# First cross-attention's preparation as one program: inputs in parts, one variance for two norms, another order of the query tiles

**Profiler page.** How to read it: one execution, slowest core, us unless ns; L and a number is a source line. 1 busy time by engine, 2 the same in 40 slices (tenths; PEclk the granted TensorE clock), 3 DMA queues, 4 the chain that set the end, 5 groups by cost and what they waited for, 6 DMA issues and landing times. The chain is left out here.

```text
span 2929.1 us, 34847 instructions
## 1 busy us (share of the span) xinstructions
PE 2466.0 (84%) x11811; PEld 1388.3 (47%) x11811; DVE 2273.9 (78%) x3098; ACT 1855.2 (63%) x2579; POOL 851.9 (29%) x478
## 2 busy tenths in 40 slices
PE   6789999998799999999999999997345676555997
PEld 3356666664244444444444444443124565344675
DVE  3587777773799999999999999994669998465554
ACT  4355555554698898888889998885334554213443
POOL 1021212110444443444444444441001000301554
PEclk8989999999899999999999999998566776656999
DMA  1010000000100000000000000000000110200211
GB/s 56 1 33 15 19 15 15 19 4 11 69 0 0 37 0 37 0 36 0 37 0 36 0 27 10 0 1 11 0 20 22 36 34 10 90 22 28 75 60 43
DMA packets 25494, 68.10 MB, mean 23 GB/s; under 512 B 3128, under 2 KB 15224, under 8 KB 23928
## 3 DMA queue, kind: packets, MB, share of 16 engines
q1 hardware_dynamic: 25344, 66.23, 6.6%
HBM read 60.91 MB, written 5.31 MB: 23 GB/s over the span
## 5 line engine op out<-in xcount | busy, mean ns | idle before, releaser
L251 PE MATMUL a_ps<-a_x,a_w 128*128 128x512 f32 x1536 | 696.2, 598 | 25.2 <-DVE a_kf L599 12.9
L251 PEld LDWEIGHTS a_ps<-a_x,a_w 128*128 128x128 f32 x1536 | 291.7, 191 | 405.1 <-issue 367.9
L774 POOL TENSOR_TENSOR a_den<-a_qf,a_ksum 128x1024 f32<-128x1024 f32 x128 | 271.1, 2118 | 512.0 <-DVE a_qf L592 475.4
L777 POOL TENSOR_TENSOR a_num<-a_qf,a_kvsum 128x1024 f32<-128x1024 f32 x128 | 294.9, 2304 | 185.4 <-DVE a_kvsum L617 185.4
L2307 DVE TENSOR_REDUCE x_rn<-x_sqk 128x8 f32<-128x512 f32 x256 | 174.3, 681 | 106.6 <-ACT x_sqk L2231 102.4
L2231 ACT ACTIVATE x_sqk<-x_b_k 128x512 f32<-128x512 f32 x256 | 153.1, 598 | 157.2 <-PE x_b_k L2143 150.8
L262 PE MATMUL a_ps<-a_att,a_w 128*128 128x512 f32 x480 | 215.8, 592 | 0.0
L592 DVE SCALAR_TENSOR_TENSOR a_qf<-a_eq,a_qf 128x1024 f32<-128x1024 f32 x128 | 195.4, 1526 | 1.7
L2124 POOL TENSOR_TENSOR x_kn<-x_craw,x_w 128x256 f32<-128x256 f32 x64 | 47.0, 734 | 511.0 <-DVE x_craw L2296 489.3
L445 ACT ACTIVATE a_den<-a_den,consts 128x1024 f32<-128x1024 f32 x128 | 147.0, 1149 | 55.8 <-POOL a_den L774 55.8
L599 DVE SCALAR_TENSOR_TENSOR a_kf<-a_ek,a_ps 128x1024 f32<-128x1024 f32 x128 | 155.5, 1215 | 29.8 <-ACT a_ps L441 22.7
(11 more groups left out here) (399 smaller groups left out, 5380.8 us busy)
## 6 DMA issues: line engine op xcount, KB each, us to landing
a_w<-layers SPq DMA_DIRECT2D x8, 2577.0 KB, 9.4
x_craw<-ctx SPq DMA_DIRECT2D x32, 256.0 KB, 2.7
y_cx<-ctx_t SPq DMA_DIRECT2D x16, 512.0 KB, 3.5
m_wb<-m_scratch SPq DMA_DIRECT2D x16, 512.0 KB, 3.9
m_w<-experts SPq DMA_DIRECT2D x8, 544.0 KB, 4.9
x_w<-xattn_w SPq DMA_DIRECT2D x1, 2048.0 KB, 7.5
x_all<-x_t SPq DMA_DIRECT2D x1, 1024.0 KB, 5.0
t_scratch<-t_q_t SPq DMA_DIRECT2D x4, 256.0 KB, 3.7
```

The costliest lines, as they stand in the source:

```text
L251: last = nc.tensor.matmul(bank(tile, j), col(par, part * HK + u * P, P), x[:, t0:t0 + BANK], start=True, stop=True)
L774: nc.gpsimd.tensor_tensor(by_batch(den[:, b, :]), by_batch(qf[:, b, :]), bcast(ksum[:, b, :], S), ALU.mult).then_inc(d_ready, 1)
L777: nc.gpsimd.tensor_tensor(by_batch(num[:, b, :]), by_batch(qf[:, b, :]), bcast(kvsum[:, b, :], S), ALU.mult).then_inc(n_ready, 1)
```

**Old kernel.**

| what | value |
|---|---|
| time, median of 3 runs (lowest to highest) | 2918.47 us (2912.57 to 2923.48) |
| profiled execution: time, span | 2930.86 us, 2929.1 us |
| busy share of the span: PE, DVE, ACT, POOL | 84%, 78%, 63%, 29% |
| landing after issue: x (1024 KB), layer weights (2048 KB) | 5.0 us, 7.5 us |
| granted PE clock, 0 to 20, 20 to 40, 40 to 60, 60 to 80 us | 1.00, 0.68, 0.84, 0.96 |
| norm, 128x512: mean subtracted (DVE), Ln and Exp (ACT), multiplied (DVE) | 0.69, 0.68 and 0.63, 0.69 us |
| one query tile: square (ACT), sum (DVE), Ln and Exp (ACT), scale (DVE), keep (ACT) | 1.03, 1.21, 0.21 and 0.31, 1.23, 1.01 us |
| vector engine's scaling of tile 0 and of tile 15 starts at | 44.90 us, 125.04 us |

**Reference program.**

```python
x = x + _L0_xattn_ref(_layernorm(x), ctx, ctx, wq, wk, wv, wo, ...)   # x 64x32x128, ctx 64x257x128

def _L0_xattn_ref(Q, K, V, ...):
    Qn, Kn, Vn = (_layernorm(a, ln1_g, ln1_b) for a in (Q, K, V))     # EPS = 1e-05
    q, k, v = (_split_heads(a @ m, ...) for a, m in ((Qn, wq), (Kn, wk), (Vn, wv)))
    qn, kn = _l2norm(q), _l2norm(k)
    attn = einsum('bhqd,bhkd->bhqk', qn, kn)                          # no softmax
    out = einsum('bhqk,bhkd->bhqd', attn, v)
    x = Q + out @ wo + bo
    ...
```

**Modification.** The two blocks of the norms, the loading blocks and the block of the query tiles become one block. x is loaded in four parts, the weights in two on ACT's queue, and the first three pairs of context rows are loaded at the start. One mean and one variance v serve both norms: the first is (x - m) times 1/sqrt(v + 1e-5) (`exp_once`, `normalise_once`), and both together are (x - m) times 1/sqrt(v (1 + 1e-5) + 1e-10) (`exp_twice`, `normalise_twice`). The squares of the norm go from POOL to ACT. Each tile's square and sum are split into halves; ACT's order is square, root of the same tile, keep of the tile two before; the rest of the norms, the `wvo` product and the last row's work are placed among the tiles.

```diff
+            def _(sp):
+                sp.dma_start(consts["all"], entry["consts"]).then_inc(c_in, 16)
+                for p in range(parts):
+                    sp.dma_start(x_in[:, of(p)], entry["x"][:, of(p)]).then_inc(x_loaded[p], 16)
+                sp.dma_start(w[:, :], dram["xattn_w"][:, X_FIRST:X_FIRST + X_MLP]).then_inc(w_loaded, 16)
...
+                for j in range(3):
+                    sp.dma_start(craw[:, j, :, :]...).then_inc(c_loaded[j], 16)
...
-            layernorm_all(nc, ln_sems, ones, eps5, src, dst, banks, tmp)
...
             def _(pe):
...
+                for p in range(parts):
+                    mean(p)
+                for p in range(parts):
+                    var(p)
+                pe.wait_ge(wq_loaded, 16)
                 queries(0)
                 queries(1)
-                pe.wait_ge(wvo_kept, 2)
+                pe.wait_ge(wr_loaded, 16)
+                pe.wait_ge(ln_log, LOGS)
+                wvo_half(0)
                 for t in range(tiles):
                     if t + 2 < tiles:
                         queries(t + 2)
                     turn(t)
+                    if t == 0:
+                        wvo_half(1)
...
+                    if t == 14:
+                        own_scores(0)
...
             def _(act):
+                act.dma_start(w0[:, X_WQ:X_WVT], dram["xattn_w"][:, X_WQ:X_WVT]).then_inc(wq_loaded, 16)
+                act.dma_start(w0[:, X_WVT:X_FIRST], dram["xattn_w"][:, X_WVT:X_FIRST]).then_inc(wr_loaded, 16)
...
                 def square(t):
-                    act.wait_ge(q_ready, t + 1)
-                    wait_past(act, ss_ready, t - 1)
-                    nc.scalar.activation(sq[:, t % 2, :], q_ps[t % 2][:, :], ACT.Square).then_inc(q_squared, 1)
+                    for j in range(2):
+                        act.wait_ge(q_ready, 2 * t + j + 1)
+                        wait_past(act, ss_ready, 2 * (t - 2) + j + 1)
+                        nc.scalar.activation(sq[:, t % 2, j * BANK:(j + 1) * BANK], ..., ACT.Square).then_inc(q_squared, 1)
...
-                square(0)
-                for t in range(tiles):
-                    if t + 1 < tiles:
-                        square(t + 1)
+                for t in range(2, tiles):
+                    square(t)
                     rsqrt(t)
-                    if t:
-                        keep(t - 1)
+                    keep(t - 2)
+                    if t == 2:
+                        exp_twice(2)
+                        keep_wvo(1)
...
+                    if t == 5:
+                        exp_once(0)
...
             def _(dve):
+                for p in range(parts):
+                    centre(p)
+                normalise_twice(0)
+                norm(0)
+                normalise_twice(1)
+                scale(0)
...
 def context_loop(...)
-                for j in range(pairs):
-                    wait_past(sp, kn_scaled, 2 * (j - 2))
+                for j in range(3, pairs):
+                    sp.wait_ge(kn_scaled, 2 * (j - 2))
...
 def perceiver(...)
-                sp.dma_start(x[:, :], x_in).then_inc(x_loaded, 16)
-                sp.dma_start(c[:, :], const_dram).then_inc(x_loaded, 16)
-                sp.wait_ge(x_loaded, 32)
```

More of the change, by code:

```diff
@@ L1769, with q_phase @@
 Y_SLOTS = ((0, 1), (2, 0), (1, 2))
-def q_phase(nc, sem, x_in, consts, dram, w, w_loaded, vec, q_res, qn, wvo, wk_hi, wk_lo):
+def q_phase(nc, sem, x_in, consts, dram, entry, w, vec, q_res, qn, wvo, wk_hi, wk_lo, craw, c_loaded):
     with ExitStack() as inner:
@@ L1779, in q_phase @@
         ones, ident, eps5, back8 = consts["mean"], consts["ident"], consts["eps5"], consts["ln256"]
+        eps10 = consts["eps10"]
         banks = [inner.enter_context(nc.psum_tensor(f"x_pa{i}", [P, HALF], F32)) for i in range(4)]
@@ L1797, in q_phase, with of, ln_bank @@
         s_own = sbi("s_own", [P, 2, 2, BANK])
[L1799 to L1807, removed]
-            layernorm_all(nc, ln_sems, ones, eps5, src, dst, banks, tmp)
+        r1 = s_own[:, :, :, :].rearrange("p a b c -> p (a b c)")
+        parts, per = TOK // BANK, TOK // P // (TOK // BANK)
+        c_in, wq_loaded, wr_loaded, w_loaded, l_loaded = (sem(n) for n in ("c_in", "wq_loaded", "wr_loaded", "w_loaded", "l_loaded"))
+        x_loaded = tuple(sem(f"x_loaded{p}") for p in range(parts))
+        ln_mean, ln_centred, ln_squared, ln_var, ln_log, r12_done, ln_normed, xq_ready, r1_done = (sem(n) for n in (
+            "ln_mean", "ln_centred", "ln_squared", "ln_var", "ln_log", "r12_done", "ln_normed", "xq_ready", "r1_done"))
+        LOGS_0_1, LOGS = 4, 2 * parts
+        def of(p):
+            return slice(p * BANK, (p + 1) * BANK)
+        def ln_bank(p):
+            return (t_ps, m_ps)[p // 2][:, p % 2 * BANK:(p % 2 + 1) * BANK]
         tiles = TOK // P
-        (xq_ready, q_ready, q_squared, ss_ready, ss_kept, ss_log, rq_done, q_scaled, q_turned, qn_kept, wvo_ready, wvo_kept,
+        (q_ready, q_squared, ss_ready, ss_kept, ss_log, rq_done, q_scaled, q_turned, qn_kept, q_kept, wvo_ready, wvo_kept,
          wk_high, wk_low) = (sem(n) for n in (
-            "xq_ready", "q_ready", "q_squared", "ss_ready", "ss_kept", "ss_log", "rq_done", "q_scaled", "q_turned", "qn_kept",
+            "q_ready", "q_squared", "ss_ready", "ss_kept", "ss_log", "rq_done", "q_scaled", "q_turned", "qn_kept", "q_kept",
             "wvo_ready", "wvo_kept", "wk_high", "wk_low"))
@@ L1820, in q_phase @@
         with nc.Block() as block:
+            @block.sync
+            def _(sp):
[3 more added lines that the diff above has]
+                sp.dma_start(w[:, :], dram["xattn_w"][:, X_FIRST:X_FIRST + X_MLP]).then_inc(w_loaded, 16)
+                sp.dma_start(ctl[:, :], dram["ctx"][:, CTX - 1, :]).then_inc(l_loaded, 16)
+                for j in range(3):
+                    sp.dma_start(craw[:, j, :, :].rearrange("p (b i) d -> p b i d", i=CT),
+                                 dram["ctx"][2 * j:2 * j + 2, 0:CT * P, :].rearrange("b (p i) d -> p b i d", i=CT)
+                                 ).then_inc(c_loaded[j], 16)
             @block.gpsimd
@@ L1827, in _, with mean, var, wvo_half @@
             def _(pe):
+                def mean(p):
+                    pe.wait_ge(x_loaded[p], 16)
+                    nc.tensor.matmul(ln_bank(p), ones[:, :], x_in[:, of(p)], start=True, stop=True).then_inc(ln_mean, 1)
+                def var(p):
+                    pe.wait_ge(ln_squared, p + 1)
+                    nc.tensor.matmul(ln_bank(p), ones[:, :], tmp[:, of(p)], start=True, stop=True).then_inc(ln_var, 1)
                 def queries(t):
-                    pe.wait_ge(xq_ready, 1 + t // 8)
+                    pe.wait_ge(xq_ready, 1 + t // per)
                     wait_past(pe, q_scaled, t - 1)
                     for j in range(2):
-                        last = nc.tensor.matmul(q_ps[t % 2][:, j * BANK:(j + 1) * BANK], xq[:, t * P:(t + 1) * P],
-                                                w0[:, X_WQ + j * BANK:X_WQ + (j + 1) * BANK], start=True, stop=True)
-                    last.then_inc(q_ready, 1)
+                        nc.tensor.matmul(q_ps[t % 2][:, j * BANK:(j + 1) * BANK], xq[:, t * P:(t + 1) * P],
+                                         w0[:, X_WQ + j * BANK:X_WQ + (j + 1) * BANK], start=True, stop=True).then_inc(q_ready, 1)
+                def wvo_half(i):
+                    wait_past(pe, wvo_kept, i)
+                    r = slice(XDH * i, XDH * (i + 1))
+                    for c in range(XH // 2):
+                        last = nc.tensor.matmul(m_ps[:, c * D:(c + 1) * D], w0[r, X_WVT + c * P:X_WVT + (c + 1) * P],
+                                                w0[r, X_WO + c * P:X_WO + (c + 1) * P], start=True, stop=True)
+                    last.then_inc(wvo_ready, 1)
                 def turn(t):
@@ L1874, in own_scores @@
                     wait_past(pe, own_done, 2 * (g - 1))
+                    pe.wait_ge(qn_kept, per * (g + 1))
                     for half in range(2):
@@ L1888, in own_outputs @@
                     last.then_inc(zl_ready, 1)
[L1890 to L1897, removed]
+                pe.wait_ge(c_in, 16)
+                for p in range(parts):
[3 more added lines that the diff above has]
+                pe.wait_ge(wq_loaded, 16)
                 queries(0)
                 queries(1)
-                pe.wait_ge(wvo_kept, 2)
+                pe.wait_ge(wr_loaded, 16)
+                pe.wait_ge(ln_log, LOGS)
+                wvo_half(0)
                 for t in range(tiles):
@@ L1904, in _ @@
                     turn(t)
-                    if t == 2:
+                    if t == 0:
+                        wvo_half(1)
+                    if t == 4:
                         turn_last_key()
-                    if t == 4:
+                    if t == 6:
                         last_keys()
-                    if t == 8:
+                    if t == 11:
                         turn_last_keys()
```

(165 more changed lines are left out.)

**Effect.** Change in run time: -1.4%.

The kernel after takes 2879.99 us (median of 4 runs, 2874.00 to 2884.53) beside 2920.97 us before (4 runs, 2912.57 to 2925.56). The ratio is 0.9858 with a 95% interval of 0.9828 to 0.9888, so about 41 us are gone, 33 to 50 by the interval.

A forecast was written before the change was run, and what follows sets the result against it. The prediction took a chain of latencies in the first 150 us, with no engine full, as the bound. Savings of 24 before the queries, 10 in the tiles and 5 at the end sum to 39 us: 2880 us, range 2866 to 2900.

The forecast's parts named there:

- What bounds the kernel: First 150 us, preparing the first cross-attention: a chain of latencies with no engine full; what it loses comes off the end.
- Queries start at about 15 us, saving 23 to 24: Before the queries: with one mean, one variance and one logarithm-exponential pair, queries start at about 15, saving 23 to 24 us.
- the first part of x would land at about 4 us: Start of the preparation: the first part of x is there at about 4 us, so four means end about 10.5.
- The chain from first mean to first query: Before the queries: four means until about 10.5 us, then variance, logarithm, exponential and two multiplications, 4 to 5 us.
- Queries before start at 38.45 us: Kernel before: first query matmul at 38.45 us, after two whole norms, the weights' product and their barriers.
- A tile in the new order takes about 3.9 us: Query tiles: square, second half of the sum, root and keeping an older tile take about 3.9 us instead of 4.87.
- Twelve us of moved work, a loop of 70 us, 10 saved: Query tiles: fifteen take 58 us plus 12 of moved norm and weight work, 70 instead of 80, saving 10 us.
- The end, 5 us: After the tiles: moving up a block of own scores saves about 2 us, and the 3.02 us context wait goes.
- The rival to the forecast: Query tiles: serial ACT order, moved work and low PE clock stretch a tile over 8.5 us, about 2940 us; slower 0.02.

**Why the prediction was right.**

The forecast of 2880 us met 2879.99, and its mechanism, a shorter chain of latencies, was right, but its terms were off in opposite ways. The main cause of the measured 41 us is that the chain of latencies in the preparation got shorter, in two parts of like size. With the kernel after brought back to whole squares and sums and the old order on ScalarE, but with one norm, the early loads and the moved work kept, the time was 2902.2 us beside 2920.4 before: 18.2 us are the preparation and its end, less what the moved work costs the tiles. With the halves in and the old order still there it was 2883.7: 18.5 us are the halved squares and sums, and the clock that came with them. The last 3.7 us, the new order's, are not clear of the spread of the two kernels' runs (2874.0 to 2884.5 and 2881.3 to 2885.9); the traces show 2.2 us in the loop for it. The context's first statistics come at 149.75, 127.41, 111.39 and 108.63 us in these four kernels, steps of 22.3, 16.0 and 2.8 us. The first step is larger than by the times, since the profiled execution of the kernel before had a slow second norm. Of the 18.2 us only the second norm was also timed alone; one block instead of several, the early loads and the new place of the weights' product were not.

- *What bounds the kernel.* Right. The preparation is a chain of waits, and what it loses comes off the end. What follows the first statistics took 2769 to 2780 us in all eight profiled executions of the two kernels and their variants, whatever preparation ran ahead, so nothing beyond that spread was given back. That 41.1 us by the end of the preparation in one pair of executions stand beside 41.0 in the medians is in part chance: the whole of that pair differs by 49 us.
- *Queries start at about 15 us, saving 23 to 24.* They start at 19.57 and save 18.9. The step that failed is that the first part of x would land at about 4 us. It was used at 8.92, because constants and x shared the DMA engines with the weights on ACT's queue and the context behind them, which the forecast counted for the weight vectors only: with those loads held until x had landed, the first mean started at 4.78 and the queries at 16.25. The Trainium skill, "DMA: Bandwidth & Descriptors", section "Queues, rings and completion order", says that each DMA engine takes turns between the queues that have work for it. The trace agrees so far, with x landing 9.3 us after issue beside the other loads and 5.0 without, though no run tells the loads on the other queue from those behind x on its own. The chain from first mean to first query was sized well: 10.65 us measured beside 11 estimated. The forecast also read the 8.71 us of the first mean before as the landing of x. By then x had already landed: SyncE waits for x before it issues the weight loads, from 6.59 us on, and the mean waited for that block to end. So the change took away a wait of 2.1 us and put a later landing of x in its place. The first issue of the weight loads before:

```profile
6.59 0.33 SPq L1802 DMA_DIRECT2D x_w<-xattn_w  x1
```

- *Queries before start at 38.45 us.* That was taken from one profile in which the second norm ran at a low clock (13.2 us). In two other executions of the same instructions it took 10.8 us, and the queries came at 34.3 and 34.4; against those the saving is 15 us. With the second norm alone left out of the kernel before, the time fell by 1 to 12 us by its interval (2915.8 beside 2920.6), less than the 13 that the profile shows.
- *A tile in the new order takes about 3.9 us.* Near: 3.85 with one multiplication of the norm in it, 3.58 bare. But the forecast gave the whole gain to the order on ACT, and no run of the order without halves tells whether that would have done. At full clock the halves bring the cycle from 4.87 to 4.44 and the order from there to 3.58. In the kernel before, the order (with the last row's work at its new places) on top of the halves shortened the loop from 69.2 to 60.3 us. In the kernel after it is worth 2.2 us of the loop, since the old order's waits take in the moved work almost for nothing: its cycle stays near 4.44 in thirteen of fifteen tiles, and its loop at 67.4. Taking back the halves as well costs 18.5 us more.
- *Twelve us of moved work, a loop of 70 us, 10 saved.* The loop was 65.2 us, 15 saved. Of it 15 times 3.58 are 53.7 us, so other work among the tiles cost 11.5, an estimate from the bare cycle. That this is near 12 is luck: the norm and weight work that the forecast meant cost 4.9 us (the loop of the kernel before with the new order and halves, which lacks it, is 60.3), and the other 6.6 are the last row's work, which its sum left out. And the 80 us before held some 6 us of query matmuls at the lower clock, which the forecast left out too. In all three kernels timed with whole squares (before, second norm left out, halves and order undone) TensorE mostly paused 2.03 us ahead of a tile's query matmuls and its clock fell in stretches; with halves and the old order it mostly paused 1.61 us, and the clock was at or near 1.00 while the tiles ran. The Trainium skill, "TensorE: Matmul & The Clock Gate", section "What's actually happening", says that the gate follows how busy the array has lately been. That fits, though no run here changed the pause alone. One long pause did not bring the clock down: in the kernel after, TensorE paused 3.04 us ahead of a tile's turning, and the query matmuls behind it ran at the full level. A query's matmuls before, with the halves alone, and this place in the kernel after:

```profile
51.13 3.65 PE L1832 MATMUL x_pa<-x_w,x_xq 128*128 128x512 f32 x4 [2.04 <-DVE x_qs L1996]
```

```profile
50.48 1.96 PE L1832 MATMUL x_pa<-x_w,x_xq 128*128 128x512 f32 x4 [1.61 <-DVE x_qs L1999]
```

```profile
68.87 1.06 PE L1871 MATMUL x_pa<-consts,x_qs 128*128 128x128 f32 x8 [3.04 <-ACT x_qn L1995]
...
69.77 1.88 PE L1856 MATMUL x_pa<-x_w,x_xq 128*128 128x512 f32 x4
```

- *The end, 5 us.* Measured 5.5: 24.7 us from last scaling to first statistics became 19.2. The wait ahead of the statistics fell from 3.02 to 0.32 us; the moved block of own scores was not timed alone.

So the sum came out (39 forecast, 41 measured) because 5 us too much in the start met 5 us too little in the loop, which is luck; the other 2 us are 0.5 at the end and 1.7 between first query and first scaling (6.45 us before, 4.72 after), for which the forecast had no term. The rival to the forecast, that ACT's serial order with PE at its low clock would stretch a tile to over 8.5 us, had the clock the wrong way round: it was the old tiles that fell to the low clock in stretches.

**What to carry to other kernels.**

In a loop that is a chain of small steps on four engines, halving a step so that the next engine starts on its first half can be worth more than a cleverer order; read the chain behind the last matmul, and price order and halving by separate runs. What an order is worth depends on the other work that can fill its waits: here 8.9 us of the loop without the norm's work among the tiles, and 2.2 us with it. What a first load is worth depends on what is issued beside it: holding back the loads that are needed later brought the first mean forward by 4.1 us and the end of the preparation by 3.3 us, though the one run of it does not show that the whole got shorter.

**What the runs showed of the hardware that was not expected.**

The same instructions took up to 4 us longer in one execution than in another by TensorE's clock: the first query matmul of the old preparation came at 38.45 us with a granted clock of 0.68 in the window of 20 to 40 us, and at 34.3 and 34.4 us with 0.91. The first matmuls of the second norm, in the kernel before and in the kernel before with the new order of the tiles:

```profile
21.51 5.46 PE L114 MATMUL x_pa<-x_q_res,consts 128*128 128x512 f32 x6 [2.43 <-PEq L105]
```

```profile
20.81 2.81 PE L114 MATMUL x_pa<-x_q_res,consts 128*128 128x512 f32 x6 [2.43 <-PEq L105]
```

A single profile of before is thus no firm price for a stretch in which the clock falls. And shortening a tile's cycle by 0.43 us, from 4.87 to 4.44, took 10.9 us off fifteen cycles in the one execution with the halves alone, not 6.4, because the query matmuls then stayed at 2.4 GHz. Nor does the granted clock of a window show every slow stretch: before, 0 to 20 us has 1.00, yet the weight loads of the first means, in front of matmuls of the same shape, start 0.86 us apart until 13.11 us and 0.43 us apart from 13.79 us on.
